# A macaron block on one core: the second feed-forward's results loaded plainly and added on VectorE, and another order of the first stage and the loop

## The diff under test

The sums of the second feed-forward are no longer made by adding transfers. The sync engine starts 8 plain loads of 1 MB, each with both results of the tokens of a group, into four buffers (YB) laid over the memory of the experts' gate and up weights, once the last slot's product has been read and all results are in DRAM. VectorE adds both halves to X in a new step, combine, which stands after every second unit of the tail, EARLY groups first. A load of a buffer's second turn waits for the combine of its first, and the store of an EARLY group for its combine. shared_add waits for no transfer. The order tables have other numbers; with low_share at 2.22 every low part of the first stage's units is made on VectorE, where 0.51 gave it about half of them and GpSimd the rest.

```diff
--- before.py
+++ after.py
@@ -105,22 +105,23 @@
          "attend": dict(T=(5, 6, 7), O=(4,), R=(4,), W=(0,), D=(1,))}
 
 
-WHEN = dict(scores=-0.12, mask=0.21, select=0.34, turn_copy=-0.15, back=0.88, attend=1.2, proj=-1.99, rope=-1.53, v_copy=-1.51, rope_sum=-1.02,
-            turn=-0.5, values=0.52, ocopy=0.92, wo_turn=1.48, wo_copy=1.61, state=0.34, phi_exp=-1.02, state_sum=0.51, state_scale=1.0,
-            state_wide=1.21, wo=1.86, phi=-0.8, wo_add=2.36, tile_stats=-8.46, tile_stats2=2.51, sum=-11.6, bias=-0.24, stats=-5.43, power=-4.84,
-            scale=-4.66, xt=-4.36, xt_copy=-4.08, xt_low=-3.85, beta=-3.09, beta_tanh=-2.69, beta_decay=-2.63, decay=-2.47, decay_read=-2.06)
-WHEN2 = dict(stats=5.66, power=6.06, scale=6.34, xt=6.56, xt_copy=6.95, xt_low=6.61, gap=0.01, rout=7.09, rout_copy=7.45, rturn=7.37, top=7.88,
-             top_tanh=8.19, rank=8.63, place=8.62, scatter=9.93, every=1.08)
-FEED = dict(split=-1.62, split_every=0.28, stats=-2.91, power=-2.74, scale=-2.4, half=0.03, xt=-2.05, xt_copy=-2.09, xt_low=-2.06, gap=0.13,
-            rout=-1.57, rout_copy=-1.55, rturn=-1.36, top=-1.41, top_tanh=-0.81, rank=-0.71, place=-0.78, scatter=-0.45, every=0.2, unit=-1.37,
-            unit_every=0.22, table=3.74, ends=-3.71, slots=-1.85, blank=-1.74, fixed=3.74, low_share=0.51, held=0.21, held_every=0.22)
+WHEN = dict(scores=-0.08, mask=0.32, select=0.69, turn_copy=-0.23, back=0.89, attend=1.24, proj=-1.98, rope=-1.55, v_copy=-1.51, rope_sum=-1.05,
+            turn=-0.51, values=0.55, ocopy=0.85, wo_turn=1.34, wo_copy=1.62, state=0.47, phi_exp=-0.88, state_sum=0.59, state_scale=0.97,
+            state_wide=2.01, wo=1.86, phi=-0.58, wo_add=2.34, tile_stats=-9.07, tile_stats2=2.43, sum=-14.28, bias=0.92, stats=-5.37, power=-4.96,
+            scale=-4.55, xt=-4.27, xt_copy=-4.13, xt_low=-3.82, beta=-2.99, beta_tanh=-2.51, beta_decay=-2.52, decay=-2.19, decay_read=-1.81)
+WHEN2 = dict(stats=5.61, power=6.07, scale=6.39, xt=6.8, xt_copy=7.05, xt_low=7.02, gap=0.0, rout=7.13, rout_copy=7.51, rturn=7.49, top=7.71,
+             top_tanh=9.28, rank=8.85, place=9.13, scatter=9.84, every=1.09)
+FEED = dict(split=-1.69, split_every=0.31, stats=-3.65, power=-3.13, scale=-2.37, half=0.11, xt=-1.93, xt_copy=-2.17, xt_low=-2.22, gap=0.06,
+            rout=-1.55, rout_copy=-1.48, rturn=-1.23, top=-1.23, top_tanh=-0.83, rank=-0.85, place=-0.99, scatter=-0.65, every=0.19, unit=-1.36,
+            unit_every=0.24, table=9.89, ends=2.58, slots=3.94, blank=-2.66, fixed=1.23, low_share=2.22, held=5.82, held_every=0.07)
 RAMP = (6, 7)
-UNITS = dict(fill=-11.28, fill_every=0.66, after=32.92, after_every=0.3)
+UNITS = dict(fill=-11.62, fill_every=0.63, after=33.42, after_every=0.34)
 AFTER_UNITS = 14
 OVER = 2
 HOLD = 1
 HELD = 6
 RELOAD = (6, 5, 4)
+YB = 4
 LAG = 3
 
 SLOT_OF = ((0, 1, 2, 0, 4, 3, 1, 2), (0, 2, 1, 3, 4, 2, 1, 5))
@@ -291,12 +292,21 @@
         late = [s for g in LATE for s in self.shared(1, g)]
         self.low_on = "dve"
         self.experts(1, late[:OVER])
-        self.sums(1, LATE + EARLY)
-        for g in EARLY:
+        groups = EARLY + LATE
+        for i, g in enumerate(groups):
+            if i >= YB:
+                self.add("store", groups[i - YB])
+            self.add("yload", g, i)
+        for g in EARLY[NG - YB:]:
             self.add("store", g)
-        for s in late[OVER:]:
+        late = late[OVER:]
+        for k, s in enumerate(late):
             s()
+            if k % 2 == 0 and k // 2 < NG:
+                self.add("combine", groups[k // 2], k // 2)
         self.flush()
+        for i in range((len(late) + 1) // 2, NG):
+            self.add("combine", groups[i], i)
         for g in LATE:
             self.add("store", g)
 
@@ -505,7 +515,11 @@
         CN = sb("CN", [P, C_ALL])
         SGU = [sb(f"SGU{k}", [P, 2, KD, HS], F32R) for k in "hl"]
         SD = [sb(f"SD{k}", [P, 3, D], F32R) for k in "hl"]
-        EGU = [sb(f"EGU{k}", [P, E, KD, 2 * HE], F32R) for k in "hl"]
+        EGU, EGUF = [], []
+        for k in "hl":
+            with nc.sbuf_tensor(f"EGU{k}f", [P, E * KD * 2 * HE], F32) as plain:
+                EGUF.append(plain)
+            EGU.append(sb(f"EGU{k}", [P, E, KD, 2 * HE], F32R))
         ED = [sb(f"ED{k}", [P, E, D], F32R) for k in "hl"]
         ER = sb("ER", [P, E, D], F32R)
         WP = [sb(f"WP{k}", [P, KD, QKV], F32R) for k in "hl"]
@@ -620,6 +634,7 @@
         Y = part(D).rearrange("p (h d) -> p h d", d=DH)
         YT = part(D).rearrange("p (k t) -> p k t", k=KD)
 
+        YR = [EGUF[i // 2][:, (i % 2) * 2 * GT * D:(i % 2 + 1) * 2 * GT * D] for i in range(YB)]
         PSA = ctx.enter_context(nc.psum_tensor("PSA", [P, 8 * 512], F32))
         PS = [PSA[:, k * 512:(k + 1) * 512] for k in range(8)]
         SCORES = PSA[:, 0:4 * 512].rearrange("p (b i t) -> p b i t", b=4, i=4)
@@ -657,6 +672,7 @@
         s_ro, s_rl, s_ex, s_qk, s_va = (sem(n) for n in ("rope_sum", "relu", "phi_exp", "qk_ready", "v_scaled"))
         s_dp, s_u, s_uw, s_av, s_sc = (sem(n) for n in ("decay", "state", "state_wide", "values", "scores"))
         s_mask, s_mcopy, s_select, s_ot = (sem(n) for n in ("masked", "mask_copied", "selected", "values_copied"))
+        s_comb, s_yl = sem("combined"), [sem(f"results{k}_loaded") for k in range(YB)]
         s_out, s_store = sem("out_ready"), sem("stored")
 
         x_view = x_d.rearrange("b (t p) d -> p t b d", p=P)
@@ -871,13 +887,23 @@
                 sp.wait_ge(s_lows, 16)
                 sp.dma_start(LOWS.bitcast(F32), lows_d).then_inc(s_lows, 16)
 
+            def yload(g, i):
+                if i == 0:
+                    ready(sp, ("g", 1, SLOTS - 1))
+                    for k in range(3):
+                        sp.wait_ge(s_ys[k], y_stores(1, k))
+                if i >= YB:
+                    sp.wait_ge(s_comb, i - YB + 1)
+                sp.dma_start(YR[i % YB].rearrange("p (c k d) -> p c k d", c=GT, k=2), y_view[1][:, g * GT:(g + 1) * GT, :, :]).then_inc(s_yl[i % YB], 16)
+
             def store(g):
-                sp.wait_ge(s_sum[g], 64)
                 if g in LATE:
                     sp.wait_ge(s_out, LATE.index(g) + 1)
+                else:
+                    sp.wait_ge(s_comb, EARLY.index(g) + 1)
                 sp.dma_start(o_view[:, g], X[:, g * GT:(g + 1) * GT, :]).then_inc(s_store, 16)
 
-            run(plan, {"load": load, "fixed": fixed, "ends": ends, "fetch": fetch, "store": store, "xt_store": xt_store, "xt_load": xt_load, "lows_store": lows_store, "lows_load": lows_load})
+            run(plan, {"load": load, "fixed": fixed, "ends": ends, "fetch": fetch, "store": store, "yload": yload, "xt_store": xt_store, "xt_load": xt_load, "lows_store": lows_store, "lows_load": lows_load})
             sp.wait_ge(s_store, 16 * NG)
 
         @block.gpsimd
@@ -915,7 +941,7 @@
                 if k == 0:
                     for y in range(3):
                         pool.wait_ge(s_ys[y], y_stores(f, y))
-                    if f == 0 or g in EARLY:
+                    if f == 0:
                         for hf in range(2):
                             taken(pool, ("py", f, g, hf))
                 else:
@@ -1253,8 +1279,6 @@
                 i = g * GT + 2 * hf
                 dve.wait_ge(s_dn, m + 1)
                 dve.wait_ge(s_wt, f * NG + g + 1)
-                if f == 1 and g in LATE:
-                    dve.wait_ge(s_sum[g], 64)
                 t = PS[at["py", f, g, hf].bank]
                 settle()
                 for c in range(2):
@@ -1325,6 +1349,15 @@
                 t = PS[at["ht", f, j].bank]
                 v.tensor_tensor(HTR[j % 2][1][:, :, :], t[:, 0:D].rearrange("p (k t) -> p k t", k=2), HTR[j % 2][0][:, :, :].bitcast(F32),
                                 ALU.subtract).then_inc(free(("ht", f, j)), 1)
+
+            def combine(g, i):
+                dve.wait_ge(s_yl[i % YB], 16 * (i // YB + 1))
+                y = YR[i % YB].rearrange("p (c k d) -> p c k d", c=GT, k=2)
+                x = X[:, g * GT:(g + 1) * GT, :]
+                settle()
+                v.tensor_tensor(x, x, y[:, :, 0, :], ALU.add)
+                settle()
+                v.tensor_tensor(x, x, y[:, :, 1, :], ALU.add).then_inc(s_comb, 1)
 
             def store(g):
                 if g in EARLY:
@@ -1413,7 +1446,7 @@
 
             run(plan, {"split": split, "stats": stats, "xt_low": xt_low, "top": top, "gate_up": gate_up, "hidden": hidden,
                        "shared_add": shared_add, "place": place, "ends": ends, "slots": slots, "expert_x": expert_x, "expert_up": expert_up,
-                       "expert_turn": expert_turn, "store": store, "tile_stats": tile_stats, "beta_decay": beta_decay, "halve": halve, "decay_read": decay_read, "rope": turned,
+                       "expert_turn": expert_turn, "store": store, "combine": combine, "tile_stats": tile_stats, "beta_decay": beta_decay, "halve": halve, "decay_read": decay_read, "rope": turned,
```

## The program it belongs to

```python
# x: (4, 1024, 256), 4096 tokens
x = x + 0.5 * ffn(layernorm(x))
x = x + deltanet(layernorm(x))        # 16 heads of 16, decayed state, then y @ Wo + bo
x = x + 0.5 * ffn(layernorm(x))

def ffn(xf):                          # 8 experts of width 176, the best 2 for each token
    weights, indices = top_k(softmax(xf @ gate_w.T), 2)
    weights = weights / weights.sum(-1, keepdims=True)
    out = sum over the token's 2 experts of w_e * ((silu(xf @ w_gate[e]) * (xf @ w_up[e])) @ w_down[e])
    sh = (silu(xf @ shw_gate) * (xf @ shw_up)) @ shw_down      # shared expert, width 352
    return out + sigmoid(xf @ shgate_w) * sh
```

## The kernel as it stood

| what | value |
|---|---|
| time, median of 3 (lowest to highest) | 939.46 us (939.3 to 940.43) |
| the profiled execution's own time, and its span | 941.23 us, 939.5 us |
| TensorE busy | 830.9 us (88%) |
| weight loads busy | 764.6 us (81%) |
| VectorE busy | 668.0 us (71%) |
| ScalarE busy | 519.8 us (55%) |
| GpSimd busy | 595.9 us (63%) |
| mean granted clock of TensorE | 0.96 |

### Its profile

How to read it: one execution, slowest core, us unless ns; L and a number is a source line. 1 busy time by engine, 2 the same in 40 slices (tenths; PEclk the granted TensorE clock), 3 DMA queues, 4 the chain that set the end, 5 groups by cost and what they waited for, 6 DMA issues and landing times. The chain is left out here.

```text
span 939.5 us, 26887 instructions
## 1 busy us (share of the span) xinstructions
PE 830.9 (88%) x8382; PEld 764.6 (81%) x8382; DVE 668.0 (71%) x2155; ACT 519.8 (55%) x1357; POOL 595.9 (63%) x698
## 2 busy tenths in 40 slices
PE   4768947999999977999999999996898999999795
PEld 3757946899999976787777778874898999999795
DVE  4886853778778556889888888884465777777243
ACT  4654531566666536776767668754323666666231
POOL 3788774466676525676889888775321666766440
PEclk9999976999999997999999999999899999999988
DMA  6746222354445454235346433154304455563799
GB/s 188 221 132 202 81 92 103 98 136 133 122 135 135 90 86 59 34 47 105 95 78 119 87 92 79 39 147 151 121 30 144 119 165 166 148 182 114 123 196 237
DMA packets 79542, 113.50 MB, mean 121 GB/s; under 512 B 9488, under 2 KB 67696, under 8 KB 78256
## 3 DMA queue, kind: packets, MB, share of 16 engines
q0 software_dynamic: 34208, 56.65, 26.3%
q1 hardware_dynamic: 45200, 55.13, 21.1%
HBM read 59.49 MB, written 52.26 MB: 119 GB/s over the span
## 5 line engine op out<-in xcount | busy, mean ns | idle before, releaser
L969 POOL DMA_INDIRECT expert_out<-MEM,YIDX x142 | 147.0, 1035 | 96.7 <-ACT MEM L1109 94.0
L1527 PE MATMUL PSA<-EGUh,MEMR 128*128 x568 | 172.4, 345 | 4.4 <-DVE MEMR L1308 2.9
L935 POOL DMA_INDIRECT expert_rows<-MEM,POSU x128 | 127.6, 997 | 60.9 <-issue 32.1
L1470 PE MATMUL PSA<-MEMR,SGUh 128*128 128x256 f32 x720 | 155.0, 299 | 5.9 <-issue 4.0
L1470 PEld LDWEIGHTS PSA<-MEMR,SGUh 128*128 128x128 f32 x720 | 121.3, 194 | 10.7 <-issue 7.8
L1077 ACT ACTIVATE MEM<-PSA 128x256 f32<-128x256 f32 (+1 forms) x96 | 36.6, 381 | 141.5 <-PE PSA L1470 72.8
L1527 PEld LDWEIGHTS PSA<-EGUh,MEMR 128*128 128x128 f32 x568 | 102.8, 188 | 7.0 <-issue 6.2
L1470 PE MATMUL PSA<-MEMR,SGUl 128*128 128x256 f32 x360 | 105.8, 294 | 2.1 <-issue 2.1
L1485 PE MATMUL PSA<-SDh,MEMR 128*128 128x256 f32 (+1 forms) x384 | 87.3, 292 | 14.8 <-DVE MEMR L1250 11.8
L1241 DVE TENSOR_TENSOR MEM<-PSA,MEM 128x256 f32<-128x256 f32 (+1 forms) x96 | 40.4, 420 | 75.7 <-ACT MEM L1077 71.3
L1527 PE MATMUL PSA<-EGUl,MEMR 128*128 x284 | 91.5, 322 | 0.0
(11 more groups left out here) (177 smaller groups left out, 2445.9 us busy)
## 6 DMA issues: line engine op xcount, KB each, us to landing
MEM<-expert_rows SPq DMA_DIRECT2D x142, 130.0 KB
X<-expert_out POOLq DMA_DIRECT2D x32, 512.0 KB, 6.3
rows_turned<-EGUl SPq DMA_DIRECT2D x7, 1024.0 KB, 4.2
MEMR<-rows_turned SPq DMA_DIRECT2D x14, 512.0 KB, 5.4
X<-in_L_attn_x SPq DMA_DIRECT2D x8, 512.0 KB, 5.6
X<-in_L_attn_bo POOLq DMA_DIRECT2D x8, 512.0 KB, 9.2
out<-X SPq DMA_DIRECT2D x8, 512.0 KB, 4.7
expert_rows<-FILL SPq DMA_DIRECT2D x30, 130.0 KB
```

Source lines behind the costliest of these rows:

```text
L935: pool.indirect_dma_start(out=rows_d[n.f], out_offset=bass.IndirectOffsetOnAxis(ap=POSU[:, k, i:i + 1], axis=0), in_=XN[n.xn][:, c, :], in ...
L969: pool.indirect_dma_start(out=y_d[f], out_offset=bass.IndirectOffsetOnAxis(ap=YIDX[:, j % 8:j % 8 + 1], axis=0), in_=YS[j % 3], in_offset= ...
L1470: last = mm(t[0:h, w * HALF:(w + 1) * HALF], SGU[b][:, w, k, j * P:j * P + h], XT[slot][a][:, k, hf * HALF:(hf + 1) * HALF], start=i == 0, ...
L1527: last = mm(t[:, 0:2 * HE], XGR[j % 2][a][:, k, :], EGU[b][:, bass.ds(e, 1), k, :], start=i == 0, stop=i == 3 * KD - 1)
```

## Timing with the edit

Slower: a run takes 0.58% more time than it did.

The changed kernel takes 945.95 us (median of 10 runs, 942.52 to 947.78) against 940.1 us for the kernel before in the same session (939.17 to 942.4): a ratio of 1.0058, interval 1.0044 to 1.0072, so 0.58% slower. The profiled execution took 944.04 us with a span of 942.2 us, 1.9 us less than the median; that of before took 1.1 us more than its median.

The account below looks back on a forecast made before the run. It took TensorE as the tail's limit at 2.14 us a unit. Tail: minus 7, plus 4, plus 2, minus 2 to 3, about minus 3 us; new order minus 1; forecast 935.5 us, range 926 to 945.

Parts of the forecast that it names:

- The loop is full on TensorE and should hardly move: Loop under the new order: hardly any change; loop and first stage together given minus 1 us, some 5 us either way.
- The new order acting mainly in the first stage: First stage: TensorE's slices read 4 to 9 tenths, GpSimd loses low parts to VectorE; with the loop, minus 1 us.
- The old stop removed: Tail: VectorE's wait for adding transfers until 890.5 goes; 5 us plus 1.5 to 3 us of clock, minus 7.
- a new one for the first load: Tail, first combine: load ends near 880 to 881, VectorE stands some 5 us, TensorE 3 to 5; plus 4.
- VectorE sets the pace for 16 units: Tail: with two additions VectorE needs 4.5 us per two units against TensorE's 4.27; about 2 us more.
- The stores unbunched: End of tail: stores that filled 8 us behind the last addition at 243 GB/s spread out; minus 2 to 3 us.
- The way to slower: Tail: loads run only at 243 GB/s, last combine near 922, end about 945 us; slower overall given 0.25.

## Looking back

### Why the prediction was wrong

I forecast 935.5 us (926 to 945), faster; the measured time is 945.95 us, 0.58% slower. **The main cause is the new order of the loop's steps.** The new tables of the loop alone, with the old tail and the old first stage, made the kernel 0.64% slower (948.2 us against 942.86; interval 0.42 to 0.87%). **The second cause is the tail**, which gives back at least what it saves: alone, with the old order, it made the kernel 0.32% slower (942.19 us against 939.64; interval 0.10 to 0.54%).

- **"The loop is full on TensorE and should hardly move", with the whole new order given at minus 1 us: this step failed, and is the larger error.** Between the first and the last projection it held (280.5 us in the mean of four traces with the old tables, 279.5 in three with the new). But a phase has two ends. In front of the loop TensorE waits for the first norm, and behind it for the table of slots; with the new tables these joints took 3.0 and 3.2 us longer in the mean of the traces. The first is firm: TensorE's waits there came to 7.7 to 8.0 us in three traces with the new tables and 5.6 to 5.9 in four with the old. The second is less so: up to TensorE's next expert product it is some 2.2 us, with the new traces 4.6 us apart. I had looked at slices of 23.5 us, in which 3 us are an eighth. The Trainium skill, on the page "PSUM — Partial Sum Buffer", section "Engine vs sequencer instructions", says that the queues of ScalarE, VectorE and GpSimd are strict FIFO. That rule agrees with the trace of the loop's new tables alone: the statistics of the first norm were done at 337.4 us, but the step that sums them up stood on VectorE behind a product, a low part and one more shared addition and began at 339.8, where before it began 0.1 us behind the statistics. This one position does not make the loss: with it put back that wait was gone, but TensorE then waited 2.4 us some 10 us earlier, behind a step of VectorE that stood 5.5 us for an adding transfer, and its waits at the joint were still 7.3 us.
- **The new order acting mainly in the first stage, where some gain might lie: it did not.** With its new table alone the kernel took 943.48 us against 942.86, ratio 1.0003 (0.9979 to 1.0026). Moving the low parts from GpSimd to VectorE there changed nothing that the times show.
- **The old stop removed, minus 7 us, and a new one for the first load, plus 4: the mechanism was right, but the new stop was put too low.** The stop before was 5.4 us and is gone. The load landed at 883.1 (I had said 880 to 881; it started at 877.6 and not near 875, and took 5.4 us); TensorE stood 3.6 us. But I counted the low clock only in the old stop. The new one has it too: a granted clock of 0.64 and then 0.50 in the windows from 884 to 892, where TensorE issued 21 products in 4 us instead of 36. By the products missing from the windows behind the stop the low clock cost about 2.5 us in either kernel (an estimate: 22 or 23 products at 9 in a microsecond). So the old stop was worth 7.9 us and the new one 6.1. Putting the combines four units later took the stop away and 2.9 us off the time (939.33 us against 942.19).
- **VectorE sets the pace for 16 units, plus 2 us: right in kind and, partly by luck, in size.** The additions are 1.23 us each (I said 1.2), 2.53 us a pair. By the Trainium skill's page "VectorE: DVE Perf Modes", section "The TRN2 errata — SBUF-src ops pay a fixed extra latency per instruction", an fp32 tensor_tensor of N columns takes (N + 151) / 0.96 ns, by my estimate from it 1,224 ns for 1,024; the rows, at 1,224 to 1,227 ns, agree. But the first additions of the eight pairs begin at 883.15 and at 917.6 us, so one comes every 4.9 us, not 4.5, where TensorE needs 4.27 for its two units. Left out were the gaps: with early combines VectorE idles 0.51 us after a pair and the next unit's low part, since ScalarE had itself waited for VectorE. (The 2.1 us that I gave VectorE's other work in two units is 2.03 by the row I took it from, which makes the forecast step still shorter.) Seven steps of 0.65 us are 4.6 us, but TensorE's waits behind its stop add up to only 1.7 us (5.3 us in all, 3.6 of it the stop). The units that TensorE is ahead hide the rest, which my sum did not count, and so two omissions nearly cancel.
- **The stores unbunched, minus 2 to 3 us: wrong.** The four stores of the LATE groups wait, in both kernels, for a signal behind all of the tail's additions. They go out together at 931.5 us before and 934.2 after, and from the last addition to the end it is 8.1 us in both (931.4 to 939.5, and 934.1 to 942.2). The diff does not change that signal; I had not followed it.
- **The way to slower was slow loads at 243 GB/s: the wrong rival.** They ran at 365 to 401 GB/s in the windows of 4 us, and all were in by about 908 us. The Trainium skill's page "Perfetto Trace Analysis", section "Roofline", puts the 16 DMA engines together at about 435 GB/s; the rate here is below that, at a DMA share of 1.04 to 1.07. The adding transfers reached 196 GB/s at a share of 1.24. Behind the first load, VectorE was never seen waiting for another.

So the measured tail is: minus 7.9 for the old stop and its low clock, plus 6.1 for the new ones, plus 1.7 for VectorE's pace, nothing from the stores: about 0 where I had minus 3. From the last gate-and-up product to the last addition it was 64.3 us before, 64.9 with the new tail alone and 64.8 with the whole change. The medians put the new tail alone at 2.55 us over the kernel before (interval 0.9 to 5.1 us); where the part that the traces do not show lies is open.

Open too is which entries of the loop's tables lengthen the joints. With the two numbers before the loop put back the kernel was still 0.36% slower (interval 0.13 to 0.60%), and with the tables of the second routing and of the shared units put back, so that only the attention steps' and the first stage's were new, 0.40% (0.18 to 0.63%). In that last kernel TensorE's waits at the first joint were 7.5 us, where they were 5.6 us with the first stage's new table alone. Since the first stage's table cost nothing, most of the loss goes with the attention steps' table; no run had that table alone.

### What to carry to other kernels

When sums move from transfers to an engine, put the first one behind the landing of its load, not behind its start, and compare that engine's step including the gaps with the pace of the bottleneck: here 4.9 us met 4.27. When the order of a pipelined loop changes, look at its first and last few microseconds, where a full engine becomes one that waits, and may then run at half clock; the body can get shorter while the joints lose more. A store that waits for a signal behind all of the work gains nothing when its inputs come sooner.

### What the runs showed of the hardware that was not expected

- The stretch with plain loads of 1 MB by the sync engine moved 365 to 401 GB/s in windows of 4 us, where the one with GpSimd's adding transfers moved 196 GB/s at a DMA share of 1.24: two to one on the same data.
- A stop of 3.6 us on TensorE was followed by a granted clock of 0.64 and 0.50 in the windows from 884 to 892 us of the tail after; a tail without that stop stayed at 1.00 through the same stretch, though it waited seven times for up to 0.9 us.
- Two kernels with the same order of steps at the joint before the loop differed there by 2.4 us in their traces (39.5 and 41.9 us), though TensorE's waits there were nearly the same (7.3 and 7.5 us). The traces with the first stage's new table reached the first product 1.6 us sooner in the mean, while the medians did not move. One trace does not settle differences of this size.
